# Two pairs of heads a slot, and a context loaded by feature, in the wide cross-attentions of a four-layer kernel

**Trace summary.** How to read it: one execution, slowest core, us unless ns; L and a number is a source line. 1 busy time by engine, 2 the same in 40 slices (tenths; PEclk the granted TensorE clock), 3 DMA queues, 4 the chain that set the end, 5 groups by cost and what they waited for, 6 DMA issues and landing times. The chain is left out here.

```text
span 2301.6 us, 47429 instructions
## 1 busy us (share of the span) xinstructions
PE 2164.1 (94%) x18946; PEld 1692.0 (74%) x18946; DVE 1244.9 (54%) x2696; ACT 938.6 (41%) x2580; POOL 319.4 (14%) x619
## 2 busy tenths in 40 slices
PE   7799999999988999999999999999999979898985
PEld 6688788878876777777777777777777766576653
DVE  6877867575732333333333333333333328888786
ACT  3344444445532433334343333433343335354442
POOL 1111111010101000000000000000000023333341
PEclk9899999999998999999999999999999989999997
DMA  7010000120006000000000300000000010000000
GB/s 246 4 34 12 22 25 21 28 90 6 10 15 238 15 0 14 14 14 14 11 2 15 74 15 7 7 14 14 14 14 0 6 33 1 10 15 6 5 6 10
DMA packets 60094, 63.08 MB, mean 27 GB/s; under 512 B 16000, under 2 KB 57024, under 8 KB 58304
## 3 DMA queue, kind: packets, MB, share of 16 engines
q1 hardware_dynamic: 59968, 61.29, 8.2%
HBM read 50.79 MB, written 10.49 MB: 27 GB/s over the span
## 5 line engine op out<-in xcount | busy, mean ns | idle before, releaser
L1446 ACT ACTIVATE l2a_exps<-l2a_ps_s,l2a_shift 128x65 f32<-128x65 f32 x512 | 153.9, 313 | 301.7 <-DVE l2a_shift L1506 301.7
L1435 ACT ACTIVATE l2a_qT<-l2a_ps_q,cols 128x256 f32<-128x256 f32 x256 | 107.3, 470 | 393.9 <-PE l2a_ps_q L1590 393.9
L1651 PE MATMUL l2a_ps_y<-shared,l2a_oT 128*128 128x256 f32 x1024 | 243.0, 380 | 0.2 <-ACT l2a_oT L1452 0.2
L1494 DVE TENSOR_SCALAR l2a_kT<-l2a_ps_k,cols 128x256 f32<-128x256 f32 x256 | 112.0, 479 | 168.8 <-PE l2a_ps_k L1590 168.8
L1651 PEld LDWEIGHTS l2a_ps_y<-shared,l2a_oT 128*128 128x128 f32 x1024 | 184.9, 191 | 20.4 <-ACT l2a_oT L1452 0.6
L1520 DVE COPY l2a_pT<-l2a_ps_p 64x256 f32<-64x256 f32 x256 | 107.9, 422 | 120.5 <-PE l2a_ps_p L1625 118.8
L1502 DVE TENSOR_REDUCE l2a_row_max<-l2a_ps_s 128x4 f32<-128x260 f32 x128 | 54.9, 429 | 191.6 <-PE l2a_ps_s L1613 191.6
L1409 POOL TENSOR_TENSOR l2a_learned<-l2a_exps,l2a_inv_sum 128x4 f32<-128x4 f32 x128 | 25.9, 202 | 874.0 <-DVE l2a_probs L1513 874.0
L1600 PE MATMUL l2a_ps_v<-shared,l2a_cT 128*128 128x512 f32 x256 | 128.0, 623 | 0.0
L1600 PE MATMUL l2a_ps_v<-l_wv,l2a_cT 128*128 128x512 f32 x256 | 126.1, 615 | 0.0
L1590 PEld LDWEIGHTS l2a_ps_k<-l2a_cT,shared 128*128 128x128 f32 x512 | 97.8, 191 | 38.2 <-issue 27.7
(11 more groups left out here) (270 smaller groups left out, 4474.9 us busy)
## 6 DMA issues: line engine op xcount, KB each, us to landing
f_c_tile<-in_ctx SPq DMA_DIRECT2D x16, 256.0 KB, 3.3
between<-f_final SPq DMA_DIRECT2D x16, 256.0 KB, 2.2
l2a_c_tile<-in_ctx SPq DMA_DIRECT2D x16, 256.0 KB, 2.8
shared<-in_l_wo SPq DMA_DIRECT2D x2, 2048.0 KB, 18.6
inside<-l2a_y_out SPq DMA_DIRECT2D x16, 256.0 KB, 2.2
f_x_tile<-in_x SPq DMA_DIRECT2D x8, 256.0 KB, 5.8
shared<-in_l_w SPq DMA_DIRECT2D x2, 1024.0 KB, 10.7
l_mlp_w<-in_l_mlp_w SPq DMA_DIRECT2D x2, 1024.0 KB, 10.5
```

Of the source, the lines that this page charges most:

```text
L1435: last = nc.scalar.activation(qT[:, n, :], ps_q[:, n * ROUND:(n + 1) * ROUND], ACT.Identity, bias=col(f"l2_bq{of(i) + 1}", 2 * p + n), sca ...
L1446: nc.scalar.activation(exps[:, m, :], ps_s[:, m * KEYS:(m + 1) * KEYS], ACT.Exp, bias=shift[:, m:m + 1], scale=scale, accum_out=row_sum[:, ...
L1494: last = nc.vector.tensor_scalar(kT[:, n, :, 0:SEQ], ps_k[:, n * ROUND:(n + 1) * ROUND].rearrange("d (m k) -> d m k", k=SEQ), col(f"l2_bk{ ...
L1651: nc.tensor.matmul(ps_y[:, u * DIM:(u + 1) * DIM], oT[:, n, u].rearrange("d b q -> d (b q)"), wo[of(i)][:, 2 * p + n, :], start=(p == 0 an ...
```

**Starting point.**

| what | us |
|---|---|
| median of 3 runs | 2308.16 |
| lowest, highest run | 2303.92, 2310.8 |
| the profiled execution | 2303.37 |
| span of the profiled execution (first to last instruction) | 2301.6 |

**Task.**

```python
def _cross_attention(q_in, kv_in, wq, bq, wk, bk, wv, bv, wo, bo, bias_k, bias_v):
    qh = (q_in @ wq + bq).reshape(b, q_len, H, K)
    kh = (kv_in @ wk + bk).reshape(b, t, H, K)
    vh = (kv_in @ wv + bv).reshape(b, t, H, K)
    kh = concatenate([kh, broadcast_to(bias_k, (b, 1, H, K))], axis=1)   # one learned key a head
    vh = concatenate([vh, broadcast_to(bias_v, (b, 1, H, K))], axis=1)   # and its value
    logits = einsum('bqhk,bthk->bhqt', qh, kh) / sqrt(K)
    weights = softmax(logits, axis=-1)
    ctx = einsum('bhqt,bthk->bqhk', weights, vh).reshape(b, q_len, H * K)
    return ctx @ wo + bo
x = x + _cross_attention(_layer_norm(x, ...), ctx_2048, ...1)
x = x + _cross_attention(_layer_norm(x, ...), ctx_2048, ...2)
```

**Modification.** A slot becomes two pairs of heads, so a round has four (`SLOTS`). All that a pair keeps between engines (`qT`, `kT`, `exps`, `probs`, `row_max`, `shift`, `row_sum`, `inv_sum`, `pT`, `oT`) exists twice. On PE a slot is: for each of the two pairs values, keys, queries, transposed probabilities, projection; then the scores of both; then the attending of both. The even pair's scores go into `ps_k`, the odd pair's into `ps_s`; attended values of the two pairs use opposite halves of `ps_o` and `ps_p`. A slot now holds both value blocks of a group, two slots ahead.

New waits: keys of an even pair wait for the exponentials of the even pair before; keys, queries and transposes of an odd pair wait for the copies of the even one; scores wait for the keys of both; `attend` waits for both `pT`, `attended_out` for both attends. ACT runs the even exponentials, then the copies of both attended pairs, then the odd exponentials. The norm of the next round stands at the end of DVE's slot 0 and is turned in PE's slot 1.

The context comes from the host laid out by feature (`ctxT`, the same numbers in another order) and is loaded into `cT` itself; `c_tile`, the transposes and the copies are gone. On SP this load stands behind the load of `x_tile` and waits for the last keys of the round.

`fold` writes its 16 heads to four groups of 32 rows (head h to group h mod 4), in tiles of 128*32; DVE fills `value_gap` with five operations instead of two, and copies all 128 rows out. The first values of the whole stage stand in the first slot.

```diff
+        SLOTS = PAIR // 2
...
-        ONES = 2 * HEADS
+        ONES, FOUR = 8, 4
...
-        c_tile = sb("c_tile", [P, 2, DIM])
...
-        qT = sb("qT", [P, 2, ROUND])
-        kT = sb("kT", [P, 2, NB * NU, KEYS])
+        qT = [sb(f"qT{r}", [P, 2, ROUND]) for r in range(2)]
+        kT = [sb(f"kT{r}", [P, 2, NB * NU, KEYS]) for r in range(2)]
...
-        value_gap = sb("value_gap", [P, HEADS, ONES + 1])
+        value_gap = sb("value_gap", [P, HEADS, 32])
...
-        o_half = [ps_o[:, 0:ROUND], ps_p[:, ROUND:2 * ROUND]]
+        low, high = slice(0, ROUND), slice(ROUND, 2 * ROUND)
+        o_half = [[ps_o[:, low], ps_p[:, high]], [ps_o[:, high], ps_p[:, low]]]
+        score_bank = [ps_k, ps_s]
...
+                def pairs(d):
+                    if d < SLOTS:
+                        return [(i, 2 * d), (i, 2 * d + 1)]
+                    return [(i + 1, 2 * (d - SLOTS)), (i + 1, 2 * (d - SLOTS) + 1)] if more else []
+
+                for j in range(SLOTS):
+                    slot(i, j, pairs(j + 2), pairs(j + 1), pairs(j), more)
...
-            slot(0, -2, (0, 0), None, None, True)
-            slot(0, -1, (0, 1), (0, 0), None, True)
+            slot(0, -2, [(0, 0), (0, 1)], [], [], True)
+            slot(0, -1, [(0, 2), (0, 3)], [(0, 0), (0, 1)], [], True)
...
+        def value_blocks(i, j, more):
+
+            g = j + 2
+            if g < SLOTS:
+                return [(i, g, 0), (i, g, 1)]
+            return [(i + 1, g - SLOTS, 0), (i + 1, g - SLOTS, 1)] if more else []
+
+        def context_of(i):
+            first = i % ROUNDS * P if isinstance(i, int) else i * P - looped[0] * ROUNDS * P
+            return ctxT[bass.ds(first, P), :].rearrange("f (c t) -> f c t", c=DC)
...
-                    sp.wait_ge(cT_in_psum, count(i, 1, 0))
+                    sp.wait_ge(res_b_ready, count(i, 2, 1))
                     sp.nop()
-                    sp.dma_start(c_tile[:], rows_of(ctx, i + 1)).then_inc(c_loaded, 16)
-                    sp.wait_ge(res_b_ready, count(i, 2, 1))
...
+                    sp.wait_ge(k_in_psum, per_pair(i, PAIR - 1))
+                    sp.nop()
+                    sp.dma_start(cT[:], context_of(i + 1)).then_inc(c_loaded, 16)
...
+                if p % 2 == 0:
+                    act.wait_ge(o_in_psum, per_pair(i, p + 1))
...
+                blocks = value_blocks(i, j, more)
+                for n in range(2):
+                    if blocks:
+                        values(*blocks[n])
+                    if (j, n) == (-2, 0):
+                        norm.scaled(act, 0)
+                    if made:
+                        queries(*made[n])
+                if j == 1 and more:
                     norm.scaled(act, i + 1)
                 if made:
-                    exponentials(*made)
-                if attended:
-                    attended_out(*attended)
-                if j == PAIR - 2:
+                    exponentials(*made[0])
+                for pair in attended:
+                    attended_out(*pair)
+                if made:
+                    exponentials(*made[1])
+                if j == 2:
...
+                if isinstance(i, int) and i == ROUNDS - 1 and j == 0:
+                    gaps(1)
+                for n in range(2):
+                    if made:
+                        keys(*made[n])
+                    if attended:
+                        probs_transposed(*attended[n])
+                for pair in made:
+                    maxima(*pair)
+                for pair in made:
+                    normalise(*pair)
+                if j == 0 and more:
                     dve.wait_ge(norm.xT_in_psum, count(i, 1, 0))
                     norm.variances(dve, i + 1)
-                if j == 3 and more:
                     norm.normalised(dve, i + 1)
...
-                nc.vector.tensor_tensor(gap_columns[:, 0:(HEADS - 1) * (ONES + 2) + 1:ONES + 2], bias_v, bv, ALU.subtract
-                                        ).then_inc(gap_ready, 1)
-                nc.vector.tensor_copy(gap_columns[:, ONES:HEADS * (ONES + 1):ONES + 1], bv).then_inc(gap_ready, 1)
+                for row_of in range(FOUR):
+                    four = slice(FOUR * row_of, FOUR * (row_of + 1))
+                    nc.vector.tensor_tensor(value_gap[:, four, row_of], bias_v[:, four], bv[:, four], ALU.subtract).then_inc(gap_ready, 1)
+                nc.vector.tensor_copy(value_gap[:, :, ONES], bv).then_inc(gap_ready, 1)
...
-                pe.wait_ge(k_ready, per_pair(i, p))
+                pe.wait_ge(k_ready, per_pair(i, p + 1 - p % 2))
...
-                            last = nc.tensor.matmul(ps_s[b * SEQ:(b + 1) * SEQ, m * KEYS:(m + 1) * KEYS],
-                                                    qT[:, n, u * P + b * SEQ:u * P + (b + 1) * SEQ], kT[:, n, b * NU + u, :],
+                            last = nc.tensor.matmul(score_bank[p % 2][b * SEQ:(b + 1) * SEQ, m * KEYS:(m + 1) * KEYS],
+                                                    qT[p % 2][:, n, u * P + b * SEQ:u * P + (b + 1) * SEQ], kT[p % 2][:, n, b * NU + u, :],
...
+                if p % 2:
+                    pe.wait_ge(pT_ready, per_pair(i, p - 1))
+                elif p:
...
-                pe.wait_ge(pT_ready, per_pair(i, p))
+                pe.wait_ge(pT_ready, per_pair(i, p + 1 - p % 2))
...
+            def keys(i, p):
+                if p % 2:
+                    pe.wait_ge(k_ready, per_pair(i, p - 1))
+                elif p:
+                    pe.wait_ge(exp_ready, count(i, 4 * PAIR, 4 * (p - 2) + 3))
+                elif not isinstance(i, int) or i:
+                    pe.wait_ge(exp_ready, count(i - 1, 4 * PAIR, 4 * (PAIR - 2) + 3))
+                project(ps_k, wk[of(i)], p, cT, k_in_psum)
+
+            def queries(i, p):
+                if p == 0:
+                    pe.wait_ge(norm.hT_ready, count(i, 1, 0))
+                if p % 2:
+                    pe.wait_ge(q_ready, per_pair(i, p - 1))
+                project(ps_q, wq[of(i)], p, hT, q_in_psum)
+
             def slot(i, j, made, attended, projected, more):
-                if made:
-                    if made[1] == 0:
-                        pe.wait_ge(norm.hT_ready, count(made[0], 1, 0))
-                    project(ps_k, wk[of(made[0])], made[1], cT, k_in_psum)
-                    project(ps_q, wq[of(made[0])], made[1], hT, q_in_psum)
-                if j == 5 and more:
-                    pe.wait_ge(v_ready, value_event(i, 3, 1))
-                    context(i + 1)
-                    if isinstance(i, int) and i == ROUNDS - 1:
-                        pe.wait_ge(folded_ready, 2)
-                    norm.transposed(pe, i + 1)
-                if j == PAIR - 1 and attended:
-                    pe.wait_ge(learnedT_ready, count(i, 1, 0))
-                if attended:
-                    transpose_probs(*attended)
-                if projected:
-                    project_out(*projected)
-                if made:
-                    scores(*made)
-                if attended:
-                    attend(*attended)
-                if j == PAIR - 2:
+                blocks = value_blocks(i, j, more)
+                for n in range(2):
+                    if blocks:
+                        values(*blocks[n])
+                    if made:
+                        keys(*made[n])
+                        if (j, n) == (-2, 0):
+                            norm.transposed(pe, 0)
+                        queries(*made[n])
+                    if (j, n) == (1, 1) and more:
+                        if isinstance(i, int) and i == ROUNDS - 1:
+                            pe.wait_ge(folded_ready, 2)
+                        norm.transposed(pe, i + 1)
+                    if attended:
+                        transpose_probs(*attended[n])
+                    if projected:
+                        project_out(*projected[n])
+                for pair in made:
+                    scores(*pair)
+                for pair in attended:
+                    attend(*pair)
+                if j == 2:
                     learned_value(i)
-                block_of = value_block(i, j, more)
-                if block_of:
-                    values(*block_of)
                 if j == -1:
                     pe.wait_ge(*first_wo_in)
                     fold(0, ps_y)
-                if isinstance(i, int) and i == ROUNDS - 1 and j == 1:
+                if isinstance(i, int) and i == ROUNDS - 1 and j == 0:
                     pe.wait_ge(*second_in)
                     fold(1, ps_x)
...
-                pe.wait_ge(gap_ready, 2 * a + 2)
+                pe.wait_ge(gap_ready, (a + 1) * (FOUR + 1))
                 for h in range(HEADS):
-                    last = nc.tensor.matmul(ps[0:ONES + 1, 0:DIM], value_gap[:, h, :], wo[a][:, h, :], start=(h == 0), stop=(h == HEADS - 1))
+                    part = slice(32 * (h % FOUR), 32 * (h % FOUR) + 32)
```

(46 more changed lines are left out.)

104 lines of the change are left out of this document (38 added, 66 removed).

**Effect.**

| what | before, us | after, us |
|---|---|---|
| median of the runs (4 each) | 2308.5 | 2252.52 |
| lowest, highest | 2303.92, 2310.8 | 2249.5, 2253.63 |
| the profiled execution | 2303.37 | 2253.63 |
| wide stage: issue of its first context load to the first matmul of the next stage | 1159.4 | 1106.0 |

What follows compares the result with a forecast made beforehand. PE was taken as the bound, busy 1112.29 of 1112.30 us in the wide attentions' steady part. -32.2 - 7.0 - 10.4 = -49.6 us gave 2253.8 from the profiled execution, 2258.6 from the median; forecast 2256, range 2246 to 2274.

Steps and rivals of the forecast that it cites:

- Part 1: PE, wide attentions: three tile changes serve two pairs instead of one, 64 x 0.50 = 32.2 us saved, new waits taken as 0.
- Part 2: Context by feature: four PE transposes a round go, 0.44 us in 16 rounds, 7.0 us saved; load hidden, slack about 3.
- Part 3: Two folds: four matmuls run side by side, 1.8 us instead of 7.02 each, 10.4 us saved.
- Part 4: Start and end of the wide stage: about 1 us gained, about 1 lost, net 0, between -3 and +3.
- The floor of 64 attends in a row: PE, attends: 64 in a row could outrun instruction issue, 0 to 0.05 us a slot, 3 us in all; taken as 0.
- The rival that the excess belongs to the group: PE slots: a group's first weights wait for a semaphore, so 32 us stay, 2288 us; 8 in 100.
- the rule that the prediction had weighed: Each packed group on PE keeps a tail at its end, making the grouping's saving smaller by 64 x 0.13 = 8 us.
- the one slow load of 16: Context load: slowest took 11.2 us, beside the weights, median 2.8; if all were that slow, 75 us cost.
- the section "The mechanism": Folds on PE: weight loads overlap running matmuls only for another row group, so the fold would be 2 x 0.9 us longer.
- The waits for queries stay: Start of the wide stage: PE's waits for queries, 0.93 us cited, remain, while values and keys start without the norm.
- the loss at the end: End of the wide stage: PE waits 1.2 us, then another 1 to 1.8, for exponentials; a loss of about 1.

Runs made afterwards that it cites:

- the context alone: The kernel before, still one pair a slot, with only the context loaded by feature into cT behind the round's last keys: 2296.36 us, ratio 0.9962.
- the old fold: The changed kernel with the earlier fold put back, 32 matmuls one after the other into 33 rows of one bank: 2261.97 us, ratio 0.9812.
- the scores and attends in turn: The changed kernel with a slot's end ordered even scores, even attends, odd scores, odd attends: 2271.85 us, ratio 0.9847.

**Why the prediction was right.**

| step | predicted, us | measured, us | where it is read |
|---|---|---|---|
| Part 1, the grouping | -32.2 | -32.5 | 16 rounds x 2.03, round of the context alone against the changed one |
| Part 2, the context | -7.0 | -6.6 and a share of the start | 15 rounds x 0.44 |
| Part 3, the folds | -10.4 | -10.4 | stage with the old fold |
| Part 4, start and end | 0 (-3 to +3) | about -4 | what is left of -53.4 |

**Part 1** held in its steps: three changes of tile a slot, their price, 64 slots' worth of them saved, and no wait in place of them. One reading was off: in the slot of the earlier trace rows where transposes follow the attending, they show 0.05 (0.27 instead of 0.22) and not the 0.11 of the values; that is once a round, 1 us in all. The floor of 64 attends in a row, of which the decoder's row spoke for up to 0.05 us a slot more, was kept: 1.09. The rival that the excess belongs to the group falls by the 0.52 us of the even scores ahead of the odd ones and by the scores and attends in turn. With it falls the rule that the prediction had weighed, the Trainium skill's "TensorE: Matmul & The Clock Gate", section "The cost: per-tile semaphore tail": by an estimate from it the saving would have been 24 us, 1.5 a round; measured are 2.03 a round.

**Part 2** held: the slack is 3.4 us against the "about 3" of the prediction, and the one slow load of 16 did not repeat. **Part 3** held to a tenth: 1.86 us against the 1.8 worked out from the recurrent stage's group. By an estimate from the section "The mechanism" of the same page of the Trainium skill each fold would have been 0.9 longer; the trace does not agree.

**Part 4** is the step that was mis-sized: net 0 was expected, and about 4 us came off, a little beyond its bound of -3. Two of its terms failed. These are the waits of PE for queries in the kernel before:

```profile
PE l2a_ps_s L1613 <- ACT l2a_qT L1435: 1.6, 2, 0.9
```

"The waits for queries stay" is wrong: they were 0.93 and 0.71 us, and 0.31 is left, because the even scores need only the even queries, projected long before, and the even scores themselves cover most of the copies of the odd ones. With the norm's wait of 1.11 instead of 1.83, which was foreseen, that is 2.05 us. PE also did less at the 1.2 GHz level, 5.50 us of work instead of 7.45; at twice the clock 1.95 us take half, an estimate of 1 us. The second term is the loss at the end. Its waits were in sum as foreseen, though not one by one: 1.69, 0.49 and 0.41 us (foreseen 1.2 and then 1 to 1.8) instead of 2.11 and 0.2. But the 3 us at the 1.2 GHz level that the execution of before spent behind its wait, 1.4 us of its time, are missing in the one of after, which had 0.95 for the whole of its end, so the loss is not seen. Together that is 2.05 + 1 + 1.4 - 0.3, near the 4 us. I had costed both ends by waits and left the clock out. How much of the 4 us belongs to the change, and how much to the clock of one execution, stays open.

In the wide stage the sum was thus 3.8 us too small (49.6 against 53.4), and that is about what separates the forecast, 2256, from the median of after. The closeness has luck in it: the medians of before lie between 2303.3 and 2308.5 us beside the runs above, and the sum alone does not choose among them.

**What to carry to other kernels.**

Where an engine is busy all the time, compare each group's pace from start to start with the same shape's best pace elsewhere in the trace: what is over, and where it stands, is what can be saved. On PE, work in the same tile belongs together, with two buffers for what lies between, as long as the order on the other engines frees the shared banks in time, which is worth working out in tenths of a microsecond. A product too small to fill the array's columns can be spread over groups of the array that run side by side, even when all of its parts add up to one result later.

**What the runs showed of the hardware.**

- A change of tile on PE costs 0.34 us out of 128*128 into 128*64 and back (0.15 and 0.20 by single starts), 0.15 between 128*64 and 64*64, and 0.50 for the three of a slot. A second group in the same tile, with its own bank and increment, starts at the undisturbed pace.
- Behind two waits of 2.0 and 2.6 us in the middle of the stage the granted clock fell to about 0.55, and four matmuls of values took 3.4 us instead of 1.83. Waits of 1.3 to 1.5 us in the other rounds of that execution were followed by values at the usual pace (1.98 for the group).
- A product of 64 columns in the wide tile took as long between its neighbours as one of 128 (0.22 us for its two instructions in both), though 64 columns in tiles that run side by side go at 0.058 a step.
- The granted clock of unchanged work differs between executions: from 600 to 690 us it was 1.00 in the execution of before and 0.94 in that of after, and the wide stage's first matmul came anywhere from 690.3 to 698.6 us in the twelve executions traced. Single profiles of this kernel therefore compare to some 8 us, stages and rounds to some tenths.
